# The order of VectorE's work in a fused transformer kernel's opening, its steps, and its phase ends

### What is the reference?

```python
x = x + attn_a(layernorm(x), Wq, Wk, Wv, Wo)       # 16 heads, 4 kv heads, D = 128; rotary + causal softmax,
                                                   # averaged with gated linear attention (gate from k)
x = x + ffn(layernorm(x), w1, w2, w3)              # ternary weights: sigmoid(x w1) * (x w2), times w3
x = x + attn_b(layernorm(x), codes, scales, biases)# 16 heads, full softmax, block-scaled 4-bit weights
x = x + ffn(layernorm(x), w1, w2, w3)
# layernorm(x) = (x - mean) / sqrt(var + 1e-5)
```

### What was edited?

Attention a, VectorE: the row sums of heads 2 and 3 move from the begin of their step to the end of the step before; inverse and normalisation of a new batch move behind the low part of the queries and of the output; batch 2 is measured at once at step -4 (before: steps -3 to -1), batch 3 in steps 0 to 3 as before; the first gate moves from step -3 to the end of step -4, the first gated queries from step -2 to the begin of step -1. ScalarE follows: log_gate and split_gates of span 0 at the end of step -4, the deviations of batch 2 at step -2. SyncE fetches batch 2 at the start. Attention b: the statistics of the third group of four tiles, all in step 1, are spread over steps 1 and 3, and their deviations and inverse go to step 3. The semaphores of both feed-forward parts and of attention b are cleared once, at the end of the program.

```diff
@@ attention a, sync
                 fetch_batch(1)
+                fetch_batch(2)
...
-                    if u in (("q", 0), ("q", 1)):
-                        fetch_batch(2 + u[1])
+                    if u == ("q", 1):
+                        fetch_batch(3)
@@ attention a, scalar
-                    if r == 2:
+                    if r == 2 and k > 0:
                         log_gate(k)
...
-                    if s in (0, 4):
-                        norm.deviations(ac, 2 + s // 4)
+                    if s in (-2, 4):
+                        norm.deviations(ac, 2 if s < 0 else 3)
...
-                    if r == 2:
+                    if r == 2 and k > 0:
                         split_gates(k)
...
                         keep_piece(z_made[s, 1])
+                    if r == 1 and k == 0:
+                        log_gate(k)
+                        split_gates(k)
@@ attention a, vector
-                    if has(s):
-                        row_sums(s, (2, 3))
-                    if 0 <= tile < TILES and tile % TPB == 0:
-                        norm.inverse(ve, tile // TPB)
-                        norm.normalise(ve, tile, x_tile(g, tile))
                     if has(s + 1):
                         turn_queries(s + 1)
                     if has(s - 1):
                         weigh_values(s - 1)
+                    if 0 <= tile < TILES and tile % TPB == 0:
+                        norm.inverse(ve, tile // TPB)
+                        norm.normalise(ve, tile, x_tile(g, tile))
+                    if s == -1:
+                        gated_queries(0)
...
                     if r == 2:
-                        gate_of(k)
+                        if k > 0:
+                            gate_of(k)
                         max_k(k)
...
                     if r == 1:
                         values(k, 1)
+                        if k == 0:
+                            gate_of(k)
+                    if s == -4:
+                        measure(range(2 * TPB, 3 * TPB))
...
                     if has(s + 1):
                         linear(s + 1)
-                    if has(s + 2) and r != 2:
+                        row_sums(s + 1, (2, 3))
+                    if has(s + 2) and r != 2 and s > -2:
                         gated_queries(s + 2)
...
-                    if -3 <= s < 4:
-                        measure({-3: (8,), -2: (9, 10), -1: (11,)}.get(s, (12 + s,)))
+                    if 0 <= s < TPB:
+                        measure((3 * TPB + s,))
@@ attention b, scalar
-                    if s == 1:
-                        norm.deviations(ac, 2)
...
                         exponentials(s + 1, (0, 1))
+                    if s == 3:
+                        norm.deviations(ac, 2)
@@ attention b, vector
-                    if s == 1:
-                        for i in range(2 * TPB, 3 * TPB):
-                            norm.statistics(ve, i, x_tile(g, i + TPB))
                     if s + 1 < ALL:
                         project("k", s + 1)
...
-                    if s == 1:
-                        norm.inverse(ve, 2)
...
                         turn_ahead(s, 3)
+                    if s in (1, 3):
+                        for i in (2 * TPB + s - 1, 2 * TPB + s):
+                            norm.statistics(ve, i, x_tile(g, i + TPB))
...
                         weigh_values(s)
+                    if s == 3:
+                        norm.inverse(ve, 2)
@@ feed-forward and attention b
-        ph.over()
+        return ph
@@ build_program
+                parts = [ffn_phase(nc, g, "ffn1", wt, w_dram, None, pair)]
+            parts.append(attention_b_phase(nc, g, a, pair, w_dram))
...
+            parts.append(ffn_phase(nc, g, "ffn2", wt, w_dram, out))
+        nc.clear_and_free_semaphores([x for part in parts for x in part.sems])
+        nc.all_engine_barrier()
```

More of the change, by code:

```diff
@@ L2111, in build_program @@
                 wt = wctx.enter_context(nc.sbuf_tensor("wt_a", [P, 3 * (W_COLS - HID)], F32R))
-                ffn_phase(nc, g, "ffn1", wt, w_dram, None, pair)
-            attention_b_phase(nc, g, a, pair, w_dram)
+                parts = [ffn_phase(nc, g, "ffn1", wt, w_dram, None, pair)]
+            parts.append(attention_b_phase(nc, g, a, pair, w_dram))
         with ExitStack() as wctx:
             wt = wctx.enter_context(nc.sbuf_tensor("wt_b", [P, 3 * (W_COLS - HID)], F32R))
-            ffn_phase(nc, g, "ffn2", wt, w_dram, out)
+            parts.append(ffn_phase(nc, g, "ffn2", wt, w_dram, out))
+        nc.clear_and_free_semaphores([x for part in parts for x in part.sems])
+        nc.all_engine_barrier()
 _INS = {
```

### Where does the old version spend its time?

One profiled execution on the slowest core, in us unless ns is written; L12 is line 12 of the kernel. 1 busy time (PEld: TensorE's weight loads), 2 busy tenths in 40 slices (PEclk: granted clock), 3 DMA queues, 4 the chain that ended last, 5 costly groups with the idle time before them and its releaser, 6 DMA issues. The chain is left out here.

```text
span 2832.9 us, 44944 instructions
## 1 busy us (share of the span) xinstructions
PE 2730.7 (96%) x15401; PEld 2335.6 (82%) x15401; DVE 1878.3 (66%) x3749; ACT 1376.2 (49%) x3345; POOL 796.1 (28%) x725
## 2 busy tenths in 40 slices
PE   6899999999999998999899999999999999999999
PEld 5788888888888887888788888888888888887887
DVE  6777777777777775445666666676766666675443
ACT  4666666666666663334344444444444444443332
POOL 3455666666666661100112010010101010000000
PEclk8999999999999999999999999999999999999999
DMA  5334232322333204100013010111111020002000
GB/s 187 111 105 132 82 134 83 118 91 83 104 99 107 90 23 140 35 1 0 1 34 81 7 38 24 23 38 23 38 23 38 14 47 1 1 12 112 16 15 30
DMA packets 94016, 165.99 MB, mean 59 GB/s; under 512 B 10160, under 2 KB 50656, under 8 KB 93792
## 3 DMA queue, kind: packets, MB, share of 16 engines
q1 hardware_dynamic: 93792, 163.12, 18.9%
HBM read 141.85 MB, written 21.23 MB: 58 GB/s over the span
## 5 line engine op out<-in xcount | busy, mean ns | idle before, releaser
L1583 POOL TENSOR_TENSOR ab_w_lo<-ab_w_raw,ab_w_hi 128x1024 fp32r<-128x1024 f32 x16 | 40.4, 2522 | 917.9 <-ACT ab_w_hi L1578 917.9
L1867 ACT ACTIVATE ab_prob<-psum,ab_ng 128x512 f32<-128x512 f32 x256 | 176.5, 689 | 227.6 <-DVE ab_ng L1960 224.4
L326 DVE TENSOR_TENSOR ffn_hid<-ffn_gate,psum 128x512 f32<-128x512 f32 x88 | 60.5, 687 | 205.6 <-PE psum L85 202.3
L1089 ACT ACTIVATE aa_prob<-psum,aa_mx 128x128 f32<-128x128 f32 (+3 forms) x256 | 132.5, 524 | 124.0 <-DVE aa_mx L1299 123.8
L1974 DVE TENSOR_TENSOR ab_pt_lo<-psum,ab_pt_hi 128x512 fp32r<-128x512 f32 x256 | 164.0, 682 | 34.9 <-ACT ab_pt_hi L1873 34.8
L699 POOL TENSOR_SCALAR aa_prob<-aa_prob,aa_ri 128x128 f32<-128x128 f32 (+3 forms) x256 | 142.7, 569 | 157.4 <-DVE aa_ri L1305 157.4
L85 PE MATMUL psum<-g_xt_hi,aa_xs 128*128 128x512 f32 x512 | 178.7, 409 | 5.3 <-DMA aa_xs<-xt_dram 2.9
L1957 DVE TENSOR_REDUCE ab_mx<-psum 128x1 f32<-128x512 f32 x256 | 175.5, 686 | 0.3 <-DVE ab_ng L1960 0.3
L1873 ACT ACTIVATE ab_pt_hi<-psum 128x512 fp32r<-128x512 f32 x256 | 138.9, 597 | 61.8 <-PE psum L1747 61.7
L85 PE MATMUL psum<-ab_xt_hi,ab_w_hi 128*128 128x512 f32 x384 | 152.0, 396 | 3.2 <-DVE ab_xt_lo L165 3.2
L85 PE MATMUL psum<-ab_xt_lo,ab_w_hi 128*128 128x512 f32 x384 | 151.7, 395 | 0.0
(11 more groups left out here) (315 smaller groups left out, 9267.4 us busy)
## 6 DMA issues: line engine op xcount, KB each, us to landing
aa_xs<-xt_dram SPq DMA_DIRECT2D x112, 512.0 KB, 4.3
aa_z_raw<-in_w SPq DMA_DIRECT2D x66, 256.0 KB, 4.0
w_dram<-g_w SPq DMA_DIRECT2D x33, 256.0 KB, 3.1
xt_dram<-aa_xs SPq DMA_DIRECT2D x16, 512.0 KB, 4.0
wt_a<-w_dram SPq DMA_DIRECT2D x6, 768.0 KB, 12.9
wt_b<-w_dram SPq DMA_DIRECT2D x6, 768.0 KB, 12.1
aa_stage<-in_Wo SPq DMA_DIRECT2D x16, 256.0 KB, 2.8
ab_w_raw<-in_wq_codes SPq DMA_DIRECT2D x8, 512.0 KB, 3.6
```

The lines of the kernel that those rows point to most:

```text
L326: ve.tensor_tensor(hid[:, i % 2, :], gate[:, i % 2, :], x_bank(i, 1), ALU.mult).then_inc(s_hid.sem)
L1089: ac.activation(prob[:, h, 0:wide(n)], b_sc[:, h % 2, 0:wide(n)], ACT.Exp, bias=mx[:, h:h + 1], accum_out=rs[:, h:h + 1]).then_inc(s_exp.sem)
L1867: ac.activation(prob[:, t % 2, :], b_sc[t % 2][:, :], ACT.Exp, bias=ng[:, t:t + 1], scale=SCALE, accum_out=rs[:, t:t + 1]).then_inc(s_exp.sem)
```

### How fast was the old version?

| | before |
|---|---|
| time, median of three | 2835.72 us |
| the profiled execution's own time | 2835.06 us |
| its span in the trace | 2832.9 us |
| TensorE matmul, busy | 2730.7 us, 96% |
| VectorE, busy | 1878.3 us, 66% |
| ScalarE, busy | 1376.2 us, 49% |
| GpSimd, busy | 796.1 us, 28% |
| 0 to 25 us: TensorE busy, DMA share, moved | 12.06 us, 0.77, 260 GB/s |
| 25 to 50 us: TensorE busy, DMA share, moved | 13.38 us, 0.69, 243 GB/s |
| 400 to 600 us: TensorE busy | 194.27 us |
| 160 to 1040 us: TensorE waited for aa_qt_lo (L1289) | 10.6 us in 13 waits |
| 160 to 1040 us: TensorE waited for aa_prob (L699) | 2.8 us in 8 waits |

### What was expected?

The prediction took TensorE, busy 96% of the span, to bound the kernel, so only its gaps could be won. Its terms, 2 + 4 + 2 + 2 = 10 us, gave 2826 us, between 2816 and 2836.

### Did it help?

About level: a run takes 0.27% more time than it did.

The changed kernel takes 2843.72 us (median of nine runs) against 2836.2 us for the kernel before in the same comparison: a ratio of 1.0027, with a 95% interval of 1.0015 to 1.0039. It is slower by about 7.5 us, where 10 us less were forecast.

The account below looks back on a forecast made before the run.

Parts of the forecast that it names:

- the probabilities come some 2 us sooner: Attention a's step begins: row sums ahead of the gated queries bring GpSimd's probabilities sooner; with the normalisation's move, 4 us won.
- The opening: Start of attention a: about 5 us freed, 3 to 5 us counted, 2 us given back; net 2 us won.
- The layernorm behind the low part of the queries: Attention a, two steps: normalisation moves behind the queries' low part; with the sooner probabilities, 4 us won together.
- Attention b: TensorE's single 3.7 us wait for the keys' low part halves, as two of four measured tiles remain ahead: 2 us won.
- the phase ends: TensorE's two sequencer waits, 5.0 us, shrink by 1.5 us each, 3 us, less 1 us for the end's clear: 2 us.
- The first boundary: End of the first feed-forward part: a clear and a barrier removed, 1.5 us won.
- The second boundary: End of attention b: a clear and a barrier removed, 1.5 us won.
- The clear at the end: End of the program: the longer semaphore clear costs 1 us.
- The strongest way to the other side: Opening: batch 2 lands late, holding VectorE's measurement before the normalisation TensorE needs; 2840 us; slower had a chance of 0.09.

### Why was the prediction wrong?

The main cause of the slower time is the move of the row sums of heads 2 and 3 to the end of the step before. With that move alone the kernel took 2847.68 us against 2838.58 us (ratio 1.0034); with the whole change but for that move it took 2833.93 us (ratio 0.9986), and with the whole change the ratio is 1.0027.

**The step that failed: "the probabilities come some 2 us sooner", counted as a gain.** The row sums were to stand ahead of VectorE's gated queries, so that GpSimd could normalise the probabilities sooner; together with the layernorm's new place this was to bring 4 us. GpSimd does start sooner, and TensorE's waits for it are gone from 160 to 1040 us (2.8 us before), though its waits for the low part of the probabilities, which VectorE makes from them, rose there from 2.1 to 4.2 us. But GpSimd now works while VectorE multiplies the gated queries, with both its inputs in SBUF as GpSimd's are. Those four instructions went from 1.14 to 1.29 and 1.50 us in two steps of four and from 2.2 to 3.1 us in the step that opens four of the spans, 13.3 us in sum over attention a. Soon behind them on VectorE is the low part of the next queries, which TensorE was already short of: it waited 10.6 us for it from 160 to 1040 us, and 14.1 us after. The forecast had that row before it, and reckoned only that the layernorm would leave that queue at two steps.

**Where it reached TensorE.** Most of the 13.3 us were hidden. The last four of the 64 query tiles show the cost most clearly: from the low part of query 59 to that of query 63 it took 56.1 us in each of six traces with the row sums in their old place, 59.7 us with this move alone and 61.4 us with the whole change. The wait for the low part of query 60 grew from 1.05 to 2.0 us, and at query 63 a wait of 1.2 us for GpSimd became one of 2.7 us for the low part. The longer waits also cost clock. At these two places ten traces have six waits of 2.0 to 2.7 us, and behind five of them the granted clock fell from 2.4 to 1.2 GHz for 3.4 to 6.8 us; behind the other fourteen, of 1.05 to 1.24 us, it never fell. An estimate: TensorE, busy at half its clock, loses about half of such a stretch, 3.4 of the changed kernel's 5.2 us in these four tiles.

That the overlap has a part in this was shown by holding GpSimd back until the gated queries are done, with VectorE's list left as it was: the ratio fell from 1.0034 (1.0023 to 1.0045) to 1.0013 (1.0004 to 1.0021), and the last four query tiles went from 59.7 to 57.1 us. The wait added for this costs nothing measurable by itself (1.0002). By the middle values the overlap is the larger part of the cost; but the difference of 0.21% is itself uncertain by some 0.14%, so that its share is not settled. The Trainium skill, page "SBUF — State Buffer", section "Who interferes with whom", states that a VectorE instruction with two SBUF inputs contends with a GpSimd instruction that reads SBUF, and that the order of issue decides which of the two is blocked. The traces agree that both lengthen (1.14 to 1.50 us, 0.94 to 1.12 us) and that VectorE's subtraction out of PSUM does not (0.67 us beside GpSimd, 0.68 us otherwise); no run here takes one pair of instructions apart to show who blocks whom.

What stays of the cost, 0.13% or 3 to 4 us, belongs to the early place itself. The trace accounts for about 1 us of it, in the last four query tiles (57.1 against 56.1 us): the early row sums wait there for ScalarE, 0.42 and 0.70 us, with the gated queries and the low part of the queries behind them. The rest is not to be told from the scatter of single executions and stays open.

**The opening, forecast at 2 us won.** With the opening alone the ratio was 0.9998 (0.9989 to 1.0006), which leaves room for the 2 us and for nothing. The mechanism was right in direction: TensorE's wait of 6.6 us for the first queries fell to 1.8 us, and 3.4 us came back at the transpose behind the four measured tiles (6.2 us in the trace of the whole change), where 2 us were counted. The forecast laid that to the four tiles' 3.2 us and to the fetch of batch 2. The trace shows more: beside GpSimd the inverse and the first normalisation behind the tiles took some 3 us longer than before, the same kind of overlap as in the steps. And 2.3 us came back as a wait for the gated queries, which run 3.7 us behind the low part.

**The layernorm behind the low part of the queries, part of the 4 us.** Alone it took 2835.84 us against 2837.57 us, a ratio of 1.0000 (0.9991 to 1.0009). It acts at two steps, and the low part of query 2 came 2.0 us sooner in that trace and that of query 3 1.3 us later.

**Attention b and the phase ends, forecast at 2 and 2 us won.** Done alone they took 2831.66 us against 2838.58 us, a ratio of 0.9979 (0.9971 to 0.9988), so 3.4 to 8.2 us where 4 were forecast. The direction was right, and the terms were mis-sized. In attention b the wait of 3.7 us for the keys went wholly, and not by half, but 3.1 us came at an output's low part; the phase took 1189.5 to 1190.5 us in the three traces with this change and 1191.4 to 1193.9 us in the seven without. The first boundary was 0.8 us shorter where 1.5 us were counted: of the two waits of TensorE on its sequencer that the forecast read together as 5.0 us, the one of 2.6 us at the end of attention a stayed as it was, and only the other, at the end of the first feed-forward part, fell, from 2.4 to 1.6 us. The second boundary can't be read from the traces: its stretch took 267.8 to 268.8 us with the change and 267.0 to 271.4 us without. The clear at the end cost 0.6 us for the 1 that was counted. A part of the 6.9 us goes with the clock: these runs had a mean granted clock of 0.9916 against 0.9903, and the 32 runs of the kernel before go from 2831.6 us at 0.994 to 2841.9 us at 0.989, by which the difference is worth some 2.7 us (an estimate). Whether the change or chance brought the better clock was not tried.

**The strongest way to the other side** named the late landing of batch 2. It did not occur: VectorE measured the four tiles from 30.36 us without a wait. The real way, two engines at one memory, was not named. The time of 2840 us given for that rival lies near the measured one by luck, not by its mechanism.

**The account.** The four parts alone add up to +0.34 - 0.02 + 0.00 - 0.21 = +0.11%, and the change measures +0.27% (0.15 to 0.39). Each term is uncertain by about 0.1%, together by 0.2%, so the difference may be chance. Whether the parts cost more together than alone is not settled: the change with and without the move of the row sums differs by 0.41%, against 0.34% for the move alone, and that is within the same uncertainty.

### What carries over to other kernels?

When a result is handed to another engine sooner, ask what the receiver will now run beside, not only what it waited for. Before work of GpSimd is started earlier, look at what VectorE runs in that stretch: here the instructions that read two tiles of SBUF got longer and the subtractions out of PSUM did not, so that a place beside the latter is the first to try for GpSimd's work. A wait of TensorE that VectorE ends is a queue: ask what a move puts ahead of it, and what that in turn waits for. And a wait that grows can cost more than its own length, when the granted clock falls behind it.

### What was not expected of the hardware?

The small instructions of a normalisation lengthened by the most, as a multiple of their own time. In the changed kernel's opening, with GpSimd at its rotation, four columns of 128 rows took 1.19 and 1.16 us (VectorE's timeline):

```profile
33.57 0.24 DVE L135 SCALAR_TENSOR_TENSOR aa_ln_stats<-aa_ln_mv,aa_ln_sd 128x4 f32<-128x4 f32 x1
33.84 1.19 DVE L138 TENSOR_TENSOR aa_ln_stats<-aa_ln_stats,aa_ln_sd 128x4 f32<-128x4 f32 x1
35.06 0.17 DVE L140 TENSOR_SCALAR aa_ln_stats<-aa_ln_stats 128x4 f32<-128x4 f32 x1
35.27 1.16 DVE L142 TENSOR_TENSOR aa_ln_rstd<-aa_ln_stats,aa_ln_sd 128x4 f32<-128x4 f32 x1
```

In the kernel before the same two, at 27 us and with GpSimd idle, took 0.17 and 0.16 us. Both read two tiles of SBUF; the one between them reads one and kept its 0.17 us. The first also reads two and took only 0.24 us, at 33.57 us, when GpSimd had 0.2 us left of an instruction (its next began at 33.75 us). The second began 0.1 us behind that next one and ended with it, at 35.0 us. An instruction that reads one tile and two columns of SBUF lengthened as well: the normalisation at 36.47 us took 1.45 us beside GpSimd, and the next one, which began before GpSimd's did, 0.53 us.

The granted clock fell for a moment behind waits of TensorE of 1 to 3 us, in some executions and not in others. The changed kernel's window, and behind it that of the kernel before (the column after POOL busy is the granted clock):

```profile
520.00:540.00 20.00, 19.68 (x116) 17.20 (x117) 10.38 (x24) 8.46 (x27) 11.42 (x13) 0.91 0.47 159
```

```profile
520.00:540.00 20.00, 20.00 (x135) 17.65 (x135) 11.68 (x24) 9.74 (x36) 12.57 (x13) 1.00 0.38 121
```

0.91 is the mean of a stretch mostly at the full 2.4 GHz and, from 521.2 us on, for 3.4 us at 1.2 GHz. TensorE had waited just before, in the changed kernel and, at the same query, in the kernel before, where the clock did not fall:

```profile
519.91 0.52 PE L852 MATMUL psum<-g_ident,aa_prob 128*128 128x128 f32 x3 [1.38 <-DVE aa_qt_lo L1293]
520.97 0.60 PE L852 MATMUL psum<-g_ident,aa_prob 128*128 128x128 f32 x3 [0.32 <-DVE aa_pt_lo L1323]
```

```profile
513.54 0.52 PE L851 MATMUL psum<-g_ident,aa_prob 128*128 128x128 f32 x3 [1.28 <-DVE aa_qt_lo L1289]
514.61 0.52 PE L851 MATMUL psum<-g_ident,aa_prob 128*128 128x128 f32 x3 [0.32 <-DVE aa_pt_lo L1319]
```

Across that stretch the changed kernel fell back by 1.65 us: it was 6.35 us behind the kernel before, and then 8.0 us. A step of 1.5 to 1.6 us stands in four of the other traces between queries 44 and 45, each time behind a wait of 1.3 or 1.4 us and one of 0.3 us, and two of these four have the row sums in their old place. Behind waits of this length a fall is part of what one execution differs by from the next, and one such step in one pair of traces says nothing of a change. Behind the waits of 2.0 to 2.7 us in the last query tiles it came in five of six.
